# A transformer block on one core: weights checked and rounded in place, and the first chunk's attention in float32 halves

**Trace summary.** The page is one execution under the profiler, slowest core; times in us unless marked ns, Lnnn a source line. Parts: engine busy times, 40 slices in busy tenths (PEclk is TensorE's granted clock), DMA queues, the critical chain, the costliest instruction groups (busy, mean ns, idle before and its releaser), DMA issues.

```text
span 804.0 us, 11046 instructions
## 1 busy us (share of the span) xinstructions
PE 789.1 (98%) x4106; PEld 676.6 (84%) x4106; DVE 469.3 (58%) x1157; ACT 331.4 (41%) x498; POOL 87.4 (11%) x109
## 2 busy tenths in 40 slices
PE   8799999999999999999999999999999999999996
PEld 8688888888888888888888888888888888888885
DVE  5885365763748447574476644675465763747234
ACT  5682532626135261443524354262532527134120
POOL 3200010200103001020012100120010200102000
PEclk9899999999999999999999999999999999999999
DMA  9520000100001000010000100000000100000000
GB/s 336 212 90 26 1 1 1 53 0 0 0 0 52 0 0 0 0 52 0 0 0 0 52 0 0 0 26 26 0 0 0 52 0 0 0 0 27 1 0 29
DMA packets 10642, 20.84 MB, mean 26 GB/s; under 512 B 640, under 2 KB 8960, under 8 KB 9216
## 3 DMA queue, kind: packets, MB, share of 16 engines
q1 hardware_dynamic: 10624, 20.60, 7.2%
HBM read 16.40 MB, written 4.19 MB: 26 GB/s over the span
## 4 chain that ended last, share of the span: by engine, by line
PE 95%; DVE 2%; DMA 1%; ACT 1%; issue 1%; SPq 0%; POOLq 0%; POOL 0%; DVEq 0%
PE main L891 58%; PE main L867 15%; PE side L771 4%; PE side L773 4%; PE side L772 4%; PE side L912 4%; PE main L912 3%; PE side L793 2%; DMA stage<-in_w 1%; PE side L836 1%; PE main L785 1%; DVE w L237 0%; ACT hid_new L435 0%; DVE n_tok L544 0%; DVE qT_lo L518 0%
## 5 line engine op out<-in xcount | busy, mean ns | idle before, releaser
L891 PE MATMUL main<-hid_hi,w 128*128 128x512 f32 x1024 | 400.9, 392 | 0.0
L891 PE MATMUL main<-hid_lo,w 128*128 128x512 f32 x1024 | 399.8, 390 | 0.0
L891 PEld LDWEIGHTS main<-hid_lo,w 128*128 128x128 f32 x1024 | 192.4, 188 | 40.2 <-DVE hid_lo L516 1.6
L891 PEld LDWEIGHTS main<-hid_hi,w 128*128 128x128 f32 x1024 | 192.4, 188 | 38.5
L410 ACT ACTIVATE hid_new<-main,scales 128x512 f32<-128x512 f32 x128 | 88.3, 690 | 324.0 <-PE main L891 323.5
L581 DVE CAST hid_hi<-hid_new 128x512 fp32r<-128x512 f32 x128 | 54.9, 429 | 239.7 <-ACT hid_new L410 238.8
L867 PE MATMUL main<-fT_hi,w 128*128 128x512 f32 x256 | 99.9, 390 | 0.0
L867 PE MATMUL main<-fT_lo,w 128*128 128x512 f32 x256 | 99.7, 390 | 0.0
L516 DVE TENSOR_TENSOR hid_lo<-hid_new,hid_hi 128x512 fp32r<-128x512 f32 x128 | 88.6, 693 | 4.4
L395 ACT ACTIVATE gated<-main,scales 128x512 f32<-128x512 f32 x64 | 44.0, 687 | 71.0 <-PE main L867 71.0
L571 DVE SCALAR_TENSOR_TENSOR gated<-main,scales,gated 128x512 f32<-128x512 f32 x64 | 47.7, 745 | 19.0 <-PE main L867 18.2
(11 more groups left out here) (103 smaller groups left out, 1009.7 us busy)
## 6 DMA issues: line engine op xcount, KB each, us to landing
stage<-in_h SPq DMA_DIRECT2D x8, 1024.0 KB, 14.4
x_tok<-in_x SPq DMA_DIRECT2D x8, 512.0 KB, 3.7
out<-y_tok SPq DMA_DIRECT2D x7, 512.0 KB, 2.9
stage<-in_w SPq DMA_DIRECT2D x3, 1024.0 KB, 7.7
out<-y_tok SPq DMA_DIRECT2D x2, 256.0 KB, 2.1
dense_raw<-in_qk SPq DMA_DIRECT2D x1, 256.0 KB, 3.9
dense_raw<-in_ov SPq DMA_DIRECT2D x1, 256.0 KB, 4.2
w_scale<-in_w_scale SPq DMA_DIRECT2D x1, 128.0 KB, 5.7
```

Source lines behind the costliest of these rows:

```text
L891: last = pe.matmul(main[o % 4][:, :], w_tile(f"h{n}", k, o * P, P), x, start=start, stop=stop)
```

**Starting point.**

| what | value |
| --- | --- |
| time, median of 3 runs | 806.02 us (805.87 to 806.98) |
| span of the profiled execution | 804.0 us |
| TensorE busy | 789.1 us (98%) |
| VectorE busy | 469.3 us (58%) |
| ScalarE busy | 331.4 us (41%) |
| GpSimd busy | 87.4 us (11%) |
| DMA read, written | 16.40 MB, 4.19 MB |

**Task.**

```python
def _L0_attn_ref(input_data, qk, ov):
    scores = jnp.einsum('bsd,de,bte->bst', input_data, qk, input_data) / SCALE
    scores = jnp.where(causal, scores, -jnp.inf)
    attn = jax.nn.softmax(scores, axis=-1)
    return jnp.einsum('bst,btd,de->bse', attn, input_data, ov)

def _L0_ffn_ref(x, w1_w, w1_s, w2_w, w2_s, h1_w, h1_s, h2_w, h2_s, w3_w, w3_s):
    h = jax.nn.silu(_tlin(x, w1_w, w1_s)) * _tlin(x, w2_w, w2_s)
    h = jax.nn.gelu(_tlin(h, h1_w, h1_s), approximate=False)
    h = jax.nn.gelu(_tlin(h, h2_w, h2_s), approximate=False)
    return _tlin(h, w3_w, w3_s)        # _tlin(x, w, s): einsum('bsi,oi->bso', x, w) * s

x = x + _layernorm(_L0_attn_ref(_layernorm(x), qk, ov))
x = x + _layernorm(_L0_ffn_ref(_layernorm(x), ...))
```

**Change tried.** The weights go straight to `w_raw`, which lies over `w`, and GpSimd rounds all eleven pieces in place, each after its sum. Three flags take the place of two: `w1` and `w2`; with `h1`; with `h2` and `w3`. VectorE sums pieces 0, 1, 5, 9 and 10, ScalarE the others. The attention of chunk 0 is done in float32 without a split, and its norms, transposes and first layer in two halves of 256 tokens; the remainders of the first half are made by GpSimd. The split of the dense weights for the later chunks moves to GpSimd. In all chunks the attention's norm is applied and added in one operation, without subtracting the mean; what is left over is taken off through `kept_shift` when the last norm is applied. The dense weights are loaded from ScalarE's queue. The loop over the chunks starts at 1; chunk 0's turn stands ahead of it.

```diff
...
-    w = place("w", W_COLS, fp32r)[0]
+    w_raw, w_at = place("w_raw", W_COLS)
+    w = place("w", W_COLS, fp32r, over=w_at)[0]
     w_first = {}
     for name, _ in W_PARTS:
         w_first[name] = sum(src.shape[1] for _, src in W_PARTS[:len(w_first)])
     PIECE = 2048
-    SLOTS = 4 * HT * S // PIECE
-    pieces = [(n, src, c) for n, src in W_PARTS for c in range(0, src.shape[1], PIECE)]
-    EARLY = SLOTS // 2
-    assert len(pieces) <= SLOTS + EARLY
-    POOL_PIECES = [1, 3, 8, 9]
-    DVE_PIECES = [n for n in range(len(pieces)) if n not in POOL_PIECES]
-    DVE_SUMS = [8]
+    pieces = [(n, c) for n, src in W_PARTS for c in range(0, src.shape[1], PIECE)]
+    FLAG_PIECES = [[n for n, piece in enumerate(pieces) if piece[0] in names]
+                   for names in (("w1", "w2"), ("h1",), ("h2", "w3"))]
+    DVE_SUMS = [0, 1, 5, 9, 10]
     ACT_SUMS = [n for n in range(len(pieces)) if n not in DVE_SUMS]
-    LAYERS = [("w1", "w2"), ("h1",), ("h2",), ("w3",)]
...
+            def load_x0(h):
+                sp.dma_start(x_tok[:, h * 2 * D:(h + 1) * 2 * D].rearrange("p (j d) -> p j d", j=2),
+                             x_in[0, h * H:(h + 1) * H, :].rearrange("(j p) d -> p j d", p=P)
+                             ).then_inc(x0_loaded[h], 16)
+            def load_piece(n, done):
+                name, c = pieces[n]
+                sp.dma_start(piece_place(n, w_raw), sources[name][:, c:c + PIECE]).then_inc(done, 16)
...
+                load_piece(n, piece_loaded[n])
+            low_any = sp.alloc_register("sp_low_any")
+            def raw_weights(stage, some):
+                wait_rounded(sp, stage)
+                for n in some:
+                    load_piece(n, raw_again[stage])
+            read_flag(sp, low_any, 0)
+            with sp.If_ne(low_any, 0):
+                raw_weights(0, FLAG_PIECES[0])
+            read_flag(sp, low_any, 1)
+            with sp.If_ne(low_any, 0):
+                raw_weights(1, FLAG_PIECES[1])
+            load_x(1)
+            read_flag(sp, low_any, 2)
+            with sp.If_ne(low_any, 0):
+                sp.wait_ge(hid_psum[1], HT)
+                raw_weights(2, range(len(pieces)))
+            store(0)
+            with sp.Fori(1, CHUNKS - 1) as i:
                 load_x(i + 1)
-                weight_tiles_123(i, i + 1)
-                weight_tiles_0(i + 1, i)
...
+            def round_piece(n):
+                wait_summed(pool, n + 1)
+                wait_piece(pool, n)
+                pool.tensor_copy(piece_place(n, w), piece_place(n, w_raw)).then_inc(pool_rounded, 1)
+            def first_low(o):
+                pool.wait_ge(hi0_set, o + 1)
+                pool.tensor_tensor(hid_lo[0][:, o * S:o * S + H], col(gated0[0], o, H),
+                                   hid_hi[0][:, o * S:o * S + H].bitcast(fp32), ALU.subtract
+                                   ).then_inc(lo0_set[0], 1)
+            def first():
+                roots("x", 0)
+                pool.wait_ge(dense_hi_set, 1)
+                pool.tensor_tensor(dense_lo[:, :], dense_raw[:, :], dense_hi[:, :].bitcast(fp32),
+                                   ALU.subtract).then_inc(dense_lo_set, 1)
+                round_piece(0)
+                root("att", 0, 0)
+                round_piece(1)
+                root("mid", 0, 0)
+                round_piece(2)
+                root("att", 0, 1)
+                root("mid", 0, 1)
+                round_piece(3)
+                round_piece(4)
+                for o in range(HT // 2):
+                    first_low(o)
+                round_piece(5)
+                for o in range(HT // 2, HT):
+                    first_low(o)
+                for n in FLAG_PIECES[2]:
+                    round_piece(n)
...
+            def copy(dst, src, ready, count, done, scale=1.0):
+                act.wait_ge(ready, count)
+                act.activation(dst, src, ACT.Copy, scale=scale).then_inc(done, 1)
...
+            def first():
+                copy(half_of(xT0, 0), two(main[0]), xT_psum, 1, xT0_set)
+                copy(half_of(qT0, 0), two(side[0]), q_psum, 1, qT0_set, scale=SCORE_SCALE)
+                copy(half_of(xT0, 1), two(main[1]), xT_psum, 2, xT0_set)
+                softmax_first(0)
+                softmax_first(1)
+                copy(half_of(qT0, 1), two(side[1]), q_psum, 2, qT0_set, scale=SCORE_SCALE)
+                sum_piece(2)
+                copy(v0[:, 2 * D:4 * D], side[3][:, :], v_psum, 2, v0_set[1])
+                sum_piece(3)
+                for j in (2, 3):
+                    softmax_first(j)
+                    copy(pT0[:, TRI0[j]:TRI0[j] + (j + 1) * P], pT0_bank[j][:, 0:(j + 1) * P],
+                         pT_psum, j + 1, pT0_set[j])
+                set_flag(0)
+                copy(half_of(fT_hi, 0), two(side[1]), fT0_psum, 1, fT0_hi_set)
+                sum_piece(4)
+                first_layer_half(0)
+                copy(half_of(fT_hi, 1), two(side[0]), fT0_psum, 2, fT0_hi_set)
+                first_layer_half(1)
+                set_flag(1)
+                for n in FLAG_PIECES[2]:
+                    if n in ACT_SUMS:
+                        sum_piece(n)
+                set_flag(2)
...
             def update_x(a, h):
-                norm_apply("att", a, h, n_tile, att_tile)
+                dve.wait_ge(rstd_set["att"], 2 * a + h + 1)
                 for j in (2 * h, 2 * h + 1):
-                    dve.wait_ge(normed["att"], TT * a + j + 1)
-                    dve.tensor_tensor(x_tile(j), x_tile(j), n_tile(j), ALU.add).then_inc(x_updated, 1)
+                    dve.scalar_tensor_tensor(x_tile(j), att_tile(j), rstd["att"][:, j:j + 1], x_tile(j),
+                                             ALU.mult, ALU.add).then_inc(x_updated, 1)
                 dve.wait_ge(x_updated, TT * a + 2 * h + 2)
                 norm_stats("mid", a, h, x_tile)
                 add_eps("mid", a, h)
+            def shifts(a):
+                dve.wait_ge(rstd_set["att"], 2 * a + 2)
+                dve.tensor_tensor(att_shift[:, :],
+                                  moments["att"][:, :].rearrange("p (j m) -> p j m", m=2)[:, :, 0],
+                                  rstd["att"][:, :], ALU.mult).then_inc(att_shift_set, 1)
...
             def norm_out_apply(f, h):
-                norm_apply("out", f, h, y_tile, y_tile)
+                dve.wait_ge(rstd_set["out"], 2 * f + h + 1)
+                dve.wait_ge(shift_kept, f + 1)
+                for j in (2 * h, 2 * h + 1):
+                    dve.scalar_tensor_tensor(out_shift[:, j:j + 1], moments["out"][:, 2 * j:2 * j + 1],
+                                             rstd["out"][:, j:j + 1], kept_shift[:, j:j + 1],
+                                             ALU.mult, ALU.add).then_inc(out_shift_set, 1)
+                for j in (2 * h, 2 * h + 1):
+                    dve.wait_ge(out_shift_set, TT * f + j + 1)
+                    dve.tensor_scalar(y_tile(j), y_tile(j), rstd["out"][:, j:j + 1],
+                                      out_shift[:, j:j + 1], ALU.mult, ALU.subtract
+                                      ).then_inc(normed["out"], 1)
...
-            def keep_resid(f, a):
-                if f is not None:
-                    dve.wait_ge(out_set, TT * f + TT)
+            def keep_resid(a):
+                dve.wait_ge(att_shift_set, a + 1)
+                dve.tensor_copy(kept_shift[:, :], att_shift[:, :]).then_inc(shift_kept, 1)
                 dve.tensor_copy(resid[:, :], x_tok[:, :]).then_inc(resid_kept, 1)
...
+            def first():
+                for h in range(2):
+                    dve.wait_ge(x0_loaded[h], 16)
+                    norm_stats("x", 0, h, x_tile)
+                    add_eps("x", 0, h)
+                norm_x_apply(0)
+                sum_piece(0)
+                copy(v0[:, 0:2 * D], side[2][:, :], v_psum, 1, v0_set[0])
+                row_maxima(0, 0, scores0_bank[0])
+                row_maxima(0, 1, scores0_bank[1])
+                for j in (0, 1):
+                    copy(pT0[:, TRI0[j]:TRI0[j] + (j + 1) * P], pT0_bank[j][:, 0:(j + 1) * P],
+                         pT_psum, j + 1, pT0_set[j])
+                sum_piece(1)
+                norm_att_stats(0, 0)
+                row_maxima(0, 2, scores0_bank[2])
+                update_x(0, 0)
+                row_maxima(0, 3, scores0_bank[3])
+                norm_mid_apply(0, 0)
+                low(half_of(fT_lo, 0), two(side[1]), half_of(fT_hi, 0), fT0_hi_set, 1, fT0_lo_set)
+                sum_piece(5)
+                norm_att_stats(0, 1)
+                first_gated_half(0, 0)
+                update_x(0, 1)
+                first_gated_half(0, 1)
+                first_gated_half(0, 2)
+                norm_mid_apply(0, 1)
+                for o in range(3, HT):
+                    first_gated_half(0, o)
+                low(half_of(fT_lo, 1), two(side[0]), half_of(fT_hi, 1), fT0_hi_set, 2, fT0_lo_set)
+                shifts(0)
```

(156 more changed lines are left out.)

459 lines of the change are left out of this document (217 added, 242 removed).

**Forecast.** TensorE, busy without a break from 56 us, was taken as the bound, so only the hidden layer's start, stalls and tail count: 806.0 - 3.7 + 0.5 + 0.3, about 803, put at 802.5 us for better overlap; range 797 to 807.5.

**Effect.** The kernel now needs 2.1% more time.

The changed kernel takes 823.54 us (median of 4 runs, 822.17 to 823.92) against 805.94 us before (median of 4, 805.62 to 806.98): a ratio of 1.0213 (95% interval 1.0195 to 1.0231), 17.6 us slower. The profiled executions have spans of 804.0 us before and 820.3 us after.

| point | before, us | after, us | later by |
| --- | --- | --- | --- |
| chunk 0, first layer: first product | 40.74 | 33.10 | -7.64 |
| chunk 0, first hidden layer: first product | 56.25 | 64.75 | +8.50 |
| transposes for the next chunk's attention | 70.77 | 83.11 | +12.34 |
| ninth gelu tile (chunk 0, second hidden layer) | 99.34 | 112.68 | +13.34 |
| last gelu tile | 789.24 | 805.29 | +16.05 |

What follows compares the result with a forecast made beforehand.

Steps and rivals of the forecast that it cites:

- the hidden layer start at 52.5 us: Chunk 0, first hidden layer: its first product was to come near 52.5 us, 3.7 us earlier than before.
- The first layer starts at about 29.5 us: Chunk 0, first layer: halving the chain ahead of it was to bring its start to about 29.5 us, 11 us earlier.
- The first half ends at 41 us, the second runs from 42.5 to 50 us: Chunk 0, first layer: gating behind a weight sum and norms, about 5 us, ends the first half at 41 instead of 37.
- a fall to 0.70 in the kernel before: Kernel before, ahead of the first layer: granted clock 0.70 in the second of two 5 us stretches where TensorE idles.
- GpSimd's queue bounds the hidden layer at about 51 us: Chunk 0: GpSimd's six roundings, eight remainders and dense split must be through before the hidden layer, at about 51 us.
- The second flag, read right after the first layer, costs 2.5 us: Chunk 0, ahead of the hidden layer: the flag stands behind ScalarE's last copies, a bubble of 2.5 us.
- From 56 us on the change leaves TensorE's part as it is: From 56 us on: TensorE busy without a break, products unchanged; only start, new stalls and tail can move the time.
- 0.5 us of stall at the next chunk's transposes, through GpSimd's roots: Behind the hidden layer's start: five more GpSimd roundings hold the next chunk's norm roots to about 65 us, 0.5 us stall.
- 0.3 us at the tail: End of the kernel: tiny operations add 0.3 us.
- The slower case that was named: GpSimd's queue takes a half more: hidden layer at 58 us, next transposes wait 5 us, 813 us; chance of slower 0.15.

**Why the prediction was wrong.**

It forecast 802.5 us and the kernel took 823.54 us against 805.94 us before: the other direction, and far outside the range.

**The main cause of the loss** is the stretch of chunk 0 up to its first hidden layer: 8.5 of the 16.3 us between the profiled executions lie there, and 12.25 us against the forecast, which had the hidden layer start at 52.5 us. The first layer starts 7.6 us earlier than before, at 33.1 us, but takes 27.9 us in place of 15.5, and the hidden layer starts at 64.75 us in place of 56.25. The first half's gating stands on VectorE's in-order queue behind a weight sum and the second half's norms, and those norms are held while GpSimd rounds weights; ahead of all that, ScalarE's queue stands on a transfer it does not yet need. The idle time that this makes on TensorE is followed by a granted clock of 0.65 to 0.67 from 40 to 55 us.

With GpSimd's roundings moved behind the norms, the wait for that transfer at its use, a weight sum on VectorE moved behind the first half, and the second branch left out (so that one check of the weights is not acted on), the kernel took 812.18 us: 11.4 of the 17.6 us came back, and the hidden layer started at 54.4 us. The granted clock stayed at 1.00 there, and the first layer's products kept TensorE busy 17.3 us, against 20.4 us in the changed kernel; so some 3 us of the gain are the clock. Of the 10.35 us that it gained, 3.5 us come with GpSimd's move alone (819.98 us), 3.25 us with the wait alone (817.02 us), and about 3.6 us are left for the sum's move, the branch and what the four do together, the clock included; the sum was not moved alone. The rest of the loss lies behind the hidden layer's start, 7.8 us of it in the changed kernel, as told below. The kernel before ran 18 products on TensorE whose results nothing reads just ahead of its first layer, and that layer ran at a granted clock of 1.00; the change leaves them out there. With the four undoings the clock held without them; what leaving them out costs in the changed kernel was not tested.

Point by point:

- *The first layer starts at about 29.5 us.* It started at 33.1 us. The missed term is the transfer of the output scales: issued from ScalarE's queue while the weights were under way on another, it landed 9.50 us after issue, at 11.68 us, and the first copy of the attention waited for it. With the wait moved, the layer started at 30.15 us, near the forecast.
- *The first half ends at 41 us, the second runs from 42.5 to 50 us.* This is the step that failed. The order of the queue was read rightly (a sum of 2.3 us and the norms ahead of the gating), but the norm applications were priced at their time alone; under GpSimd's work the three pairs took 2.75, 2.24 and 3.85 us in place of 0.73. Nor had the sum a term for the clock behind the idle time, though the forecast quotes a fall to 0.70 in the kernel before. The halves ended at about 49 and 61 us. Of the 12.25 us by which the hidden layer came later than forecast, 3.6 us are the late start, about 4.7 us the first half, 2.7 us the second with the turn between them, and 1.2 us the idle time ahead of the hidden layer. That halving itself is to blame is not what the runs say: with the layer in full width and all else as changed the kernel took 826.65 us.
- *GpSimd's queue bounds the hidden layer at about 51 us.* GpSimd was done with what that layer needs at 51.4 us, as forecast, but by then it was not the last. It hurt as a blocker of VectorE, not as a late producer. That the time came out is luck: the remainders took 0.70 us each and the split 2.34 us, where 1.07 and about 4 were put in, and waits made up the rest.
- *The second flag, read right after the first layer, costs 2.5 us.* TensorE idled 3.27 us, but with the flag set before the layer's end it still idled 2.70 us, and without the second branch 2.33 us. The size was near, the cause named was mostly wrong, and the true one is open.
- *From 56 us on the change leaves TensorE's part as it is.* The products are the same, but the seven chunk borders took 2.7 us more, 0.39 us each: from the ninth gelu tile to the last it was 692.61 us against 689.90 before. With the norms as before, and all else as changed, it was 689.35 us, so the fused norms are the cause. That it is their small shift operations on VectorE, which stand between the gatings of the next first layer, is a reading of the trace: no run took them out alone.
- *0.5 us of stall at the next chunk's transposes, through GpSimd's roots.* They came 12.34 us later than before, 3.84 us more than the hidden layer. The first 32 products of the hidden layer ran 1.60 us longer than at full clock (9.11 against 7.51 us), 0.64 us went to the sums for the third flag, and TensorE waited about 1.1 us for norms. Those stood on VectorE behind gelu tiles that ScalarE began only after the third flag, at 74.5 us, and not behind GpSimd's roundings, which ended at 74.0 us with the first of these norms' statistics still to come at 78.9 us. This reading is from the trace and was not tested.
- *0.3 us at the tail.* The tail grew by about 0.25 us.

The slower case that was named, GpSimd's queue taking half as long again, is not what happened: its roundings took 1.90 us each.

How the hold looks: the pair of norm applications (two VectorE operations that write `n_tok`) that began at 40.30 us, 0.1 us after GpSimd's roundings, ended at 44.15 us, 0.15 us after them. The Trainium skill says in "SBUF — State Buffer", section "Who interferes with whom", that a port pair shared by both engines is locked for a whole instruction by whichever starts first, against VectorE's operations in a two-port mode, or with two SBUF inputs where GpSimd's operation reads SBUF too. This trace does not show the mode, but the hold agrees, 3.85 us against 0.73, and an update with one input in PSUM and one in SBUF under a rounding at 25.6 us kept its 0.88 us for two.

**What to carry to other kernels.**

Before giving an idle engine more work, look at what its operations do to the engines beside it: GpSimd's roundings and its split stretched three pairs of short VectorE operations by 6.6 us in all. Splitting a stage in halves gains little where the second half's preparation stands ahead of the first half's work in one in-order queue, as here: the halved layer took 27.9 us. And a wait placed at the head of an engine's program, harmless while its transfer came first, becomes the start of everything when the transfer lands late beside larger ones: here it held the first copy to 11.70 us, and with the wait moved that copy began at 8.76 us.

**What the runs showed of the hardware that was not expected.**

- GpSimd's roundings keep their 1.9 us while VectorE's norm application waits, and the hold reaches other VectorE operations with two inputs in SBUF: with the four undoings, which move the roundings and the split behind the norms, a remainder of 128x256 that takes 0.41 us took 1.42 us at 46.22 us (rounding from 45.46 to 47.36 us) and 2.18 us at 51.48 us (split from 50.84 to 53.38 us).
- The granted clock fell to 0.65 to 0.67 from 40 to 55 us, after TensorE had been busy 2.27 us of the 5 us from 35 on, and to 0.66 from 65 to 70 us after 1.73 us of the 5 us from 60 on. With the four undoings it stayed at 1.00 up to 70 us, though TensorE was busy only 2.66 us of the 5 us from 40 on and 2.67 us of those from 50 on.
- TensorE idled 2.3 to 3.3 us at the end of the first branch in the changed kernel and in all six kernels built from it, also in the one where TensorE read no second flag and no second branch followed, and not at all in the kernel before. In each of these seven traces one transfer of instructions (0.02 MB) runs 2.5 to 3.5 us ahead of the hidden layer's first product, about where the idle time begins; in the kernel before there is one 1.2 us ahead of that product. Whether TensorE waits for it was not tested, so why it idles is open.
